# Score products over all 128 rows, with zeros in the keys' operand of each head

## The edit

`KA` holds four planes in place of two, one for each head: the head's 63 or 64 rows stand in their half and the other half is zero, and the score products, in both passes, read all the rows (126 or 128). `QA` keeps two heads to a plane, with the row of the maximum of each head now in rows 126 and 127. The tables that the first pass multiplies or adds on VectorE lie in six places, each for one head, in place of two sets of four. In the causal layers the first pass no longer adds the mask by a product; the diagonal blocks' maximum is taken by a VectorE instruction that adds the mask and reduces. Outside the causal layers the first pass goes through the heads one after the other.

```diff
-MAX_ROW = HALF - 1
+MAX_ROW = P - 2
+TABLES = 6
-FIRST_HEADS = (2, 0, 3, 1)
...
-        self.parts = [(h, i, m, min(CH, (T if self.full else P * (i + 1)) - CH * m))
-                      for i in range(TPB) for m in range(T // CH) if self.full or P * (i + 1) > CH * m for h in FIRST_HEADS]
+        if self.causal:
+            self.parts = [(h, i, m, min(CH, P * (i + 1) - CH * m))
+                          for i in range(TPB) for m in range(T // CH) if P * (i + 1) > CH * m for h in HEADS]
+        else:
+            self.parts = [(h, i, m, min(CH, (T if self.full else P * (i + 1)) - CH * m))
+                          for h in range(GH) for i in range(TPB) for m in range(T // CH) if self.full or P * (i + 1) > CH * m]
...
-                KA = [sb(f"KA{i}", [P, 2, T], bf16, where=mem) for i in range(3)]
+                KA = [sb(f"KA{i}", [P, GH, T], bf16, where=mem) for i in range(3)]
...
-                            rows = rows_of(hd, MAX_ROW)
-                            ins = nc.tensor.matmul(dst[:, 0:width], QA[n % 3][rows, hd % 2, i * P:(i + 1) * P],
-                                                   KA[n % 3][rows, hd % 2, m * CH:m * CH + width], start=True, stop=True)
-                            if p.causal and P * (i + 1) <= CH * (m + 1):
-                                ins = nc.tensor.matmul(dst[:, width - P:width], ident_b[:], tri[:], start=False, stop=True,
-                                                       skip_group_check=True)
-                            ins.then_inc(m_scores.sem, 1)
+                            nc.tensor.matmul(dst[:, 0:width], QA[n % 3][0:MAX_ROW, hd % 2, i * P:(i + 1) * P],
+                                             KA[n % 3][0:MAX_ROW, hd, m * CH:m * CH + width], start=True,
+                                             stop=True).then_inc(m_scores.sem, 1)
...
-                            rows = rows_of(hd, MAX_ROW + (not p.full))
-                            ins = nc.tensor.matmul(dst, KA[n % 3][rows, hd % 2, j * P:(j + 1) * P],
+                            rows = slice(0, MAX_ROW if p.full else P)
+                            ins = nc.tensor.matmul(dst, KA[n % 3][rows, hd, j * P:(j + 1) * P],
                                                    QA[n % 3][rows, hd % 2, I * CH + q0:(I + 1) * CH], start=True, stop=not by_pe)
...
-                        nc.tensor.matmul(score_bank(n, u, x), pick[rows_of(hd), :],
-                                         QA[n % 3][rows_of(hd), hd % 2, I * CH:(I + 1) * CH],
+                        nc.tensor.matmul(score_bank(n, u, x), pick[:, hd // 2, :],
+                                         QA[n % 3][:, hd % 2, I * CH:(I + 1) * CH],
                                          start=False, stop=True, skip_group_check=True).then_inc(lowered.sem, 1)
...
+                            if p.causal and P * (i + 1) <= CH * (m + 1):
+                                v.wait_ge(*m_taken(max(0, M0[n] + s - 1)))
+                                v.wait_ge(*m_scores(M0[n] + s + 1))
+                                nc.vector.tensor_tensor_reduce(out=waste[:, s % 2, 0:width], in0=src, in1=upto[:, CH - width:CH],
+                                                               scale=1.0, scalar=NEG * 1e8, op0=ALU.add, op1=ALU.max,
+                                                               accum_out=mx[:, hd, i, m:m + 1]).then_inc(m_taken.sem, 1)
+                                continue
```

More of the change, by code:

```diff
@@ L451, in main @@
                 waste = sb("waste", [P, 2, CH], bf16, where=mem)
-                tab_m = sb("tab_m", [P, 2, GH * TABX], bf16, where=mem)
+                tab_m = sb("tab_m", [P, TABLES * TABX], bf16, where=mem)
                 tab_e = sb("tab_e", [P, GH, T], where=mem)
-                tab_p = tab_m[:, 1, GH * T:(GH + PARTS) * T].rearrange("p (r t) -> p r t", t=T)
-                tri = sb("tri", [P, P], bf16, where=mem)
+                tab_p = tab_m[:, TABLES * T:(TABLES + PARTS) * T].rearrange("p (r t) -> p r t", t=T)
+                upto = sb("upto", [P, CH], bf16, where=mem)
+                tri = upto[:, CH - P:CH]
                 ident_b = sb("ident_b", [P, P], bf16, where=mem)
-                pick = sb("pick", [P, P], bf16, where=mem)
+                pick = sb("pick", [P, 2, P], bf16, where=mem)
                 w = sb("w", [P, 5, P], where=mem)
@@ L512, in main @@
                 far_ready = [sig(f"at_far_operands{i}") for i in range(2)]
-                tabm, tabe = [sig(f"at_max_table{i}") for i in range(2)], [sig(f"at_exp_table{i}") for i in range(GH)]
+                tabm, tabe = [[sig(f"at_max_table{k}{i}") for i in range(TABLES)] for k in range(2)], [sig(f"at_exp_table{i}") for i in range(GH)]
                 tabp = sig("at_bias_parts")
@@ L638, in lowest, with table_of @@
                     return L0[n] + PLAN[n].near.index((u, hd)) + 1
-                def rows_of(hd, rows=HALF):
-                    return slice(HALF * (hd // 2), HALF * (hd // 2) + rows)
+                def table_of(e, hd):
+                    full = PLAN[epochs[e][0]].full
+                    g = GH * (e if full else e - SPARSE0) + hd
+                    return int(not full), g % TABLES, g // TABLES
                 def v_slot(b, k):
@@ L744, in second_scores @@
                         else:
-                            rows = rows_of(hd, MAX_ROW + (not p.full))
-                            ins = nc.tensor.matmul(dst, KA[n % 3][rows, hd % 2, j * P:(j + 1) * P],
+                            rows = slice(0, MAX_ROW if p.full else P)
+                            ins = nc.tensor.matmul(dst, KA[n % 3][rows, hd, j * P:(j + 1) * P],
                                                    QA[n % 3][rows, hd % 2, I * CH + q0:(I + 1) * CH], start=True, stop=not by_pe)
                         if u in p.diagonal:
-                            ins = nc.tensor.matmul(dst[:, 0:P], tri[:], ident_b[:], start=False, stop=True, skip_group_check=True)
+                            ins = nc.tensor.matmul(dst[:, 0:P], tri, ident_b[:], start=False, stop=True, skip_group_check=True)
                         if by_pe:
@@ L991, in load @@
                                                 [[0, m], [GH * T, HD], [1, 2 * T]])).then_inc(ready[i].sem, 16)
-                                sp.dma_start(KA[i][row:row + m * HD, :, :],
+                                sp.dma_start(KA[i][row:row + m * HD, 2 * s:2 * s + 2, :],
                                              at(k3_d, base + s * (2 * T), [[GH * T, m * HD], [1, 2 * T]])).then_inc(ready[i].sem, 16)
@@ L1015, in load_far, with load_tab_m @@
                             row += rows
-                    def load_tab_m(e):
+                    def load_tab_m(e, heads):
                         n, l, g = epochs[e]
@@ L1020, in load_tab_m @@
                         width = TABX if full else T
[L1021 to L1024, removed]
+                        if e == SPARSE0:
+                            sp.wait_ge(*m_taken(M0[n]))
+                        for hd in heads:
+                            kind, i, turn = table_of(e, hd)
+                            if turn > 0:
+                                before_e, before_hd = divmod(GH * (e - SPARSE0 * kind) + hd - TABLES, GH)
+                                last = epochs[before_e + SPARSE0 * kind][0] + 1
+                                sp.wait_ge(*m_taken(M0[last] + (before_hd + 1) * (PLAN[last].NP // GH)))
+                            sp.dma_start(tab_m[:, i * width:(i + 1) * width],
                                          at(decayb_t if full else biasr_t, (g * GH + hd) * (P * width),
-                                            [[width, P], [1, width]])).then_inc(tabm[e % 2].sem, 16)
+                                            [[width, P], [1, width]])).then_inc(tabm[kind][i].sem, 16)
                     def load_tab_e(e):
@@ L1041, in store_row @@
                         for s in range(2):
-                            sp.dma_start(QA[n % 3][HALF * s + MAX_ROW:HALF * s + MAX_ROW + 1, :, :],
+                            sp.dma_start(QA[n % 3][MAX_ROW + s:MAX_ROW + s + 1, :, :],
                                          nrow[2 * TPB * s:2 * TPB * (s + 1), :]).then_inc(n_stored.sem, 16)
@@ L1190, in _ @@
                     slots = other()
-                    sp.dma_start(tri[:], t["causal"][:, T - P:T]).then_inc(once.sem, 16)
+                    sp.dma_start(upto[:], t["causal"][:, T - CH:T]).then_inc(once.sem, 16)
                     sp.wait_ge(*zeroed(7))
@@ L1194, in _ @@
                         for s in range(2):
-                            sp.dma_start(KA[i][HALF * s + MAX_ROW:HALF * s + MAX_ROW + 1, :, :], t["ones"][:, 0:2 * T]).then_inc(once.sem, 16)
+                            sp.dma_start(KA[i][MAX_ROW + s:MAX_ROW + s + 1, 2 * s:2 * s + 2, :], t["ones"][:, 0:2 * T]).then_inc(once.sem, 16)
                     for s in range(2):
-                        sp.dma_start(pick[HALF * s + MAX_ROW:HALF * s + MAX_ROW + 1, :], t["pick"][ROWS:ROWS + 1, :]).then_inc(once.sem, 16)
```

(20 more changed lines are left out.)

## The program it belongs to

```python
x = x + causal_attention(layernorm(x))            # scores masked above the diagonal
x = x + experts(layernorm(x))
x = x + decay_attention(layernorm(x))             # scores * decay[h, |q - k|], all keys
x = x + experts(layernorm(x))
x = x + sparse_attention(layernorm(x))            # a fixed set of offsets, scores + bias[h, q - k]
x = x + experts_and_shared(layernorm(x))
x = x + rope_causal_attention(layernorm(x))
x = x + experts_and_shared(layernorm(x))
# each attention:
scores = q @ k.T / sqrt(8)                        # per batch and head, 1024 x 1024
out = softmax(change(scores)) @ v
```

## Where the time went without the edit

| | before |
|---|---|
| median of 2 runs | 6168.26 us |
| profiled execution, its own time | 6179.08 us |
| span of the profile | 6177.3 us |
| TensorE busy | 4972.6 us (80%) |
| VectorE busy | 3017.8 us (49%) |
| ScalarE busy | 2185.4 us (35%) |
| GpSimd busy | 1386.6 us (22%) |
| mean granted TensorE clock | 0.713 |

### Profiler output for the unedited kernel

One profiled execution on the slowest core, in us unless ns is written; L12 is line 12 of the kernel. 1 busy time (PEld: TensorE's weight loads), 2 busy tenths in 40 slices (PEclk: granted clock), 3 DMA queues, 4 the chain that ended last, 5 costly groups with the idle time before them and its releaser, 6 DMA issues. The chain is left out here.

```text
span 6177.3 us, 63775 instructions
## 1 busy us (share of the span) xinstructions
PE 4972.6 (80%) x20685; PEld 1592.7 (26%) x20733; DVE 3017.8 (49%) x7956; ACT 2185.4 (35%) x4554; POOL 1386.6 (22%) x1061
## 2 busy tenths in 40 slices
PE   0599989999677777777777787777778899999995
PEld 0122323333122111122122122222222333333332
DVE  3344344444554555545555556666666453433430
ACT  0133434334243333333333344443333334344342
POOL 0000222223212100021012022223232324133145
PEclk9655657556576555667667678787888778687687
DMA  6211121121311211121111112222222111111111
GB/s 171 90 31 40 35 57 45 37 67 44 80 53 43 84 42 36 51 55 53 55 48 53 52 41 60 68 60 75 67 68 63 40 54 50 57 44 37 34 36 47
DMA packets 205175, 342.96 MB, mean 56 GB/s; under 512 B 37238, under 2 KB 108422, under 8 KB 204828
## 3 DMA queue, kind: packets, MB, share of 16 engines
q1 hardware_dynamic: 195040, 306.91, 18.0%
q10 hardware_dynamic: 9804, 31.98, 1.8%
HBM read 284.44 MB, written 85.65 MB: 60 GB/s over the span
## 5 line engine op out<-in xcount | busy, mean ns | idle before, releaser
L1395 ACT ACTIVATE Ex<-bank 128x512 f32<-128x512 f32 (+3 forms) x3328 | 1617.6, 525 | 2269.3 <-PE bank L762 1087.3
L1430 DVE CUSTOM_DVE_ANT_0 waste<-bank,tab_m 128x512 bf16<-128x512 f32 (+3 forms) x1792 | 1083.5, 629 | 983.8 <-PE bank L707 980.5
L746 PE MATMUL bank<-QA,KA 64*128 64x512 bf16 (+4 forms) x2816 | 1069.8, 420 | 368.8 <-ACT Ex L1395 361.8
L1421 DVE TENSOR_REDUCE mx<-bank 128x1 f32<-128x512 f32 (+3 forms) x1536 | 818.5, 554 | 1065.6 <-PE bank L710 740.8
L707 PE MATMUL bank<-KA,QA 63*128 63x512 bf16 (+3 forms) x3328 | 1192.8, 438 | 81.1 <-DVE mx L1430 26.1
L729 PE MATMUL bank<-Ex,V_sb 128*9 128x512 f32 (+3 forms) x6656 | 1092.9, 741 | 0.1
L1774 POOL TENSOR_SCALAR common<-common 128x512 f32<-128x512 f32 x272 | 404.8, 1488 | 1989.0 <-ACT common L1362 1366.9
L1682 DVE TENSOR_TENSOR bank<-bank,tab_e 128x512 f32<-128x512 f32 (+1 forms) x1088 | 662.3, 623 | 176.2 <-PE bank L746 122.5
L746 PEld LDWEIGHTS bank<-QA,KA 64*128 64x128 bf16 (+1 forms) x2816 | 254.8, 98 | 1161.8 <-ACT Ex L1395 713.1
L707 PEld LDWEIGHTS bank<-KA,QA 63*128 63x128 bf16 x3328 | 266.4, 98 | 1020.3 <-issue 473.6
L762 PE MATMUL bank<-QA,pick 64*128 64x512 bf16 x512 | 265.2, 518 | 195.1 <-DVE bank L1682 194.5
(11 more groups left out here) (145 smaller groups left out, 2970.1 us busy)
## 6 DMA issues: line engine op xcount, KB each, us to landing
common<-wt_d SPq DMA_DIRECT2D x272, 256.0 KB, 3.3
q_d<-split SPq DMA_DIRECT2D x192, 96.0 KB, 1.9
k_d<-split SPq DMA_DIRECT2D x192, 96.0 KB, 1.9
tab_e<-decay_t SPq DMA_DIRECT2D x32, 512.0 KB, 5.8
tab_m<-decayb_t SPq DMA_DIRECT2D x32, 480.0 KB, 5.5
QA<-q_d SPq DMA_DIRECT2D x128, 96.0 KB
KA<-k_d SPq DMA_DIRECT2D x128, 96.0 KB
KF<-k_d SPq DMA_DIRECT2D x192, 64.0 KB, 3.3
```

The lines of the kernel that those rows point to most:

```text
L746: ins = nc.tensor.matmul(dst, KA[n % 3][rows, hd % 2, j * P:(j + 1) * P], QA[n % 3][rows, hd % 2, I * CH + q0:(I + 1) * CH], start=True, s ...
L1395: nc.scalar.activation(Ex[:, (U0[n] + u) % 2, hd, 0:CH - q0], score_bank(n, u, x)[:, 0:CH - q0], ACT.Exp).then_inc(exped.sem, 1)
L1421: nc.vector.tensor_reduce(mx[:, hd, i, m:m + 1], src, AX.X, ALU.max).then_inc(m_taken.sem, 1)
L1430: nc.vector.tensor_tensor_reduce(out=waste[:, s % 2, 0:width], in0=src, in1=tab_m[:, e % 2, c0:c0 + width], scale=1.0, scalar=NEG * 1e8, o ...
```

## A guess before measuring

TensorE was taken to bound the causal layers, sharing the path with VectorE in the decay layer. From 6168 us, 375 off the causal stretches and 315 off the rest left about 5480, stated as 5450 us, range 4950 to 6200.

## Timing with the edit

Faster: a run takes 17.3% less time than it did.

The kernel after takes 5099.16 us (median of 2 runs, 5095.56 to 5102.75) against 6168.26 us: a ratio of 0.8267, 95% interval 0.815 to 0.8384, 1,069 us less.

The account below looks back on a forecast made before the run.

Parts of the forecast that it names:

- TensorE bounds the causal layers, and a low clock there isn't idleness: Causal layers: TensorE busy 811 of 883 us at clock 0.64; around 658 us it works without a gap, yet clock drops.
- All rows make drops of the clock rarer: Score products covering 126 to 128 rows, zeros included: clock drops become rarer; at 0.9 the 811 us become about 577.
- The mask's gain and the lost pairs cancel: First pass: removing 1,024 mask products saves some 190 us of TensorE; 512-column products in opposite halves lose their overlap; net zero.
- VectorE's 85 us of accumulator reads lie mostly in idle time: The mask in 1,024 diagonal maxima adds about 0.08 us each on VectorE, 85 us, mostly in its idle time.
- The sum: 16% off the causal stretches, 10% off the rest: Causal stretches, about 2350 us, lose 375; the 3130 us between 1500 and 4632 lose 315.
- The other side: the clock doesn't follow, the pairs are lost, some 6400 us: Clock doesn't follow rows; some 700 formerly paired 512-column products cost 0.43 us each; near 6400 us. Slower by over 2%: 0.16.

## Looking back

### Why the prediction was right in direction and clock, and took too little

The main cause of the 1,069 us: the score products covered 63 or 64 rows, and that held TensorE back in two ways. It kept the clock low, and it made TensorE wait at each change to a product over more rows.

By an estimate from the traces the clock is the larger part. The mean granted clock rose from 0.713 to 0.902, so the time at 1.2 GHz fell from some 3,550 us to some 1,000 us. How long a product holds TensorE was read from the distance to the next start, where the shape stays the same: 0.22 us at 2.4 GHz and 0.43 us at 1.2 GHz for 512 columns of bf16, 0.98 us and 1.83 us for eight value products. Summed over all the products that started at the lower level, with products that ran side by side counted once, the low clock held TensorE for an estimated 1,240 us before and 310 us after: 930 us less.

The waits come second: 6,044 changes of row shape outside the value products before and 31 after, at 0.105 us each, an estimated 630 us less. Against both stands the lost overlap of products in opposite halves: 900 products had run beside the next one, an estimated 280 us. With some 100 us for the first pass's mask products and for products that the trace lacks, the sum is about 1,380 us, and TensorE is busy for 1,387 us less. The time fell by only 1,069 us, since TensorE's idle time grew from 1,205 to 1,508 us.

The runs bear both ways out, though the first step moves both at once. The kernel after was taken, with 63 or 64 rows in its score products and all heads in the lower half, so that none run side by side: 6274 us at 0.673. Two more rows of zeros (65 and 66) took the changes away: 5521 us at 0.77. From there to 126 and 128 rows, at the same 33 changes, the clock rose to 0.902 and the time fell by 422 us to 5099 us. The other way round, small 64-row products put ahead of the score products of the kernel after, 12,231 changes in all, made it 5686 us, 587 us more, with the clock still at 0.886.

- *TensorE bounds the causal layers, and a low clock there isn't idleness.* The first half holds: those layers lost 28% and 23% of their length when TensorE got faster. The second was read too fast. The stretch around 658 us shows no gap, and the prediction saw in it work over half the rows or on a few columns. But every second product there covers 128 rows:

```profile
657.19 0.33 PE L746 MATMUL bank<-QA,KA 64*128 64x384 bf16 x1
657.45 0.23 PE L749 MATMUL bank<-ident_b,tri 128*128 128x128 bf16 x1
657.62 0.33 PE L707 MATMUL bank<-KA,QA 63*128 63x384 bf16 x1
657.88 0.23 PE L710 MATMUL bank<-tri,ident_b 128*128 128x128 bf16 x1
```

The stretch is full of waits that the spans hide: the 128-column product is followed after 0.17 us (a median of 0.162 us over the trace) between neighbours of 63 or 64 rows, and after 0.05 us in the kernel after. This is the step that failed: a timeline without gaps was taken for an array at work, and the waits at changes of row shape, an estimated 635 us, stand in no term of the sum.

- *All rows make drops of the clock rarer.* Right, and the forecast 0.9 was met by 0.902. With all heads in the lower half, 63 and 64 rows and 5,589 changes gave 0.673, 65 and 66 rows with 33 changes 0.77; 126 and 128 rows with 33 changes gave 0.902, and with 12,231 changes put in 0.886. So where the rows are all covered, changes hardly lower the clock; what gave 0.10 back at the step from 64 to 66 rows, the changes or the rows, is not shown. The Trainium skill (TensorE: Matmul & The Clock Gate, Part 1, What's actually happening) says that the default is throttled and that activity releases it. The trace doesn't agree if the profile's busy spans are taken for that activity: the first causal layer was busy for 92% (1229.65 of 1338 us) at 0.61, and for 76% (724.25 of 958 us) at 0.90.
- *The mask's gain and the lost pairs cancel.* Nearly, with the score products at 63 or 64 rows: there the mask products on TensorE cost 284 us (6213 against 5930 us), and laying all heads in one half, so that no two products run side by side, cost 344 us (6274 against 5930 us). But the mask was priced by its own spans, at 190 us; its products cost more, and they brought 1,668 changes of row shape. With all rows it is free: put back on TensorE in the kernel after, it made 5102 us of 5099 us. The part of the diff that moves the mask was thus worth nothing beside the rows.
- *VectorE's 85 us of accumulator reads lie mostly in idle time.* Right: they measured 85.3 us, and the kernel after with the mask on TensorE instead, without those reads, was no faster.
- *The sum: 16% off the causal stretches, 10% off the rest.* Both terms were too small, 375 and 315 us. The causal layers gave 28% and 23% (380 and 278 us, 658 together), decay and sparse 17% and 7% (338 and 84 us, 422 together). The forecast let other engines' waits take back much of the clock's gain. They took some: TensorE's idle time in the first causal layer grew from 108 to 234 us. But the waits at changes were missing. Scaling TensorE's busy time there by the clock, 1229.65 us times 0.61 over 0.90, leaves 833 us; 745 us were measured with the mask on TensorE as before, though no products run side by side any more. Of what the runs varied, only the waits at changes of row shape, which count as busy at either clock, go that way.
- *The other side: the clock doesn't follow, the pairs are lost, some 6400 us.* This is what came where the rows weren't covered: with 63 or 64 rows and all heads in the lower half, no pairs are left, the clock is 0.673 and the time 6274 us, the mask on VectorE included.

What stays open: in the step from 64 to 66 rows, 752 us, the waits are an estimated 447 us of TensorE (4,257 changes fewer outside the value products, at 0.105 us) and the clock's rise from 0.673 to 0.77 some 570 us by the sum over products used above; TensorE is busy for 955 us less. How that busy time divides among the 752 us isn't shown, nor why the clock rose. And from 66 rows to 126 and 128 the added rows are zero in the keys alone; in the queries they hold another head's values. No run has zeros in both, so covered rows and rows with values aren't parted.

### What to carry to other kernels

Read matmuls by the distance between starts, not by spans or idle time: if a 128-column product is followed only after 0.16 us at 2.4 GHz, look for neighbours of another shape. When products of 64 rows or fewer are woven among larger ones, try padding them with zero rows over 64, or better to all 128: it cost no array time here (512 columns hold TensorE for about 0.22 us at 2.4 GHz with 64 rows, 66 or 128) and needs only room for the zeros. Weigh products in opposite halves, side by side, against that: here their overlap was worth 344 us, and going from 64 rows to all of them, in a kernel without such overlap, 1,174 us (6274 to 5099 us). And price the clock and the waits apart: a mean clock alone would have missed some 600 us of waits, and the count of changes alone some 900 us of low clock.

### What the runs showed of the hardware that was not expected

- A change between up to 64 rows and more than 64 costs about 0.105 us, at 2.4 GHz (0.162 against 0.056 us, 0.319 against 0.219 us) and at 1.2 GHz (0.538 against 0.426 us) alike. The Trainium skill (TensorEngine Tiling (Array Packing), Key Properties) says "Changing tiling mode (not just tile) drains the TensorE". The trace agrees; and 65 rows, tried here, are followed by 128 rows without that wait. A change of columns alone has it too: from a product on 128 columns of the array to a value product on 9, in the kernel after, 0.149 us against 0.056 us.
- The granted clock was higher where the products covered more rows, with zeros in the keys for more than half of them: 0.77 with 65 and 66 rows and 0.902 with 126 and 128, with 33 changes of row shape and no products side by side in both.
- The same 1,024 mask products of 128 rows cost 284 us among products of 63 or 64 rows and 3 us among products of 126 or 128.
